# An attention and feed-forward kernel: mask and slopes as contraction rows, one k/v projection, value products by PSUM half, a new order

## What was changed

The mask and the slopes become 40 further contraction rows (64 to 103) of the score matmuls: 32 rows of mask, 4 of slopes and 4 of ones, loaded into kx and qx by DMA, so that the bias matmul of chunk 0 and the bias addition on VectorE fall away. k and v are projected by one matmul group into 128 columns instead of two; the values are turned by VectorE and spread by ScalarE copies into a zeroed block-diagonal tile, which has 64 columns, and the TensorE transposes (turn_v) fall away. A chunk's value products now share one PSUM bank: the eight matmuls of group 0 go to its lower 64 partitions and then the eight of group 1 to its upper 64. The subject matrices of chunks 0 and 1 are selected by a small matmul with a one-hot operand instead of gathers. All eight low parts of the feed-forward weights are made on GpSimd. The loads and the order on every engine are new.

```diff
+GD = KVH * HD
+KROWS = GD + T + 2 * KVH
...
+def score_rows():
+
+    start = 2.0 ** (-2.0 ** (-(np.log2(H) - 3.0)))
+    slopes = np.array([start ** (i + 1) for i in range(H)], np.float32).reshape(REP, KVH)
+    s, g = np.arange(T), np.arange(KVH)
+    k_mask = np.broadcast_to((s[:, None] == s)[:, None, :], (T, KVH, T))
+    k_slope = (g[:, None] == g)[:, :, None] * s.astype(np.float32)
+    k_one = np.broadcast_to((g[:, None] == g)[:, :, None], (KVH, KVH, T))
+    k = np.concatenate([x.astype(np.float32).reshape(-1, KVH * T) for x in (k_mask, k_slope, k_one)])
+    r = np.arange(REP)
+    r = (r % RH) * 2 + r // RH
+    q_mask = np.broadcast_to(np.where(s[:, None] > s, np.float32(MASKED), np.float32(0))[:, None, :], (T, REP, T))
+    q_slope = np.broadcast_to(slopes[r].T[:, :, None], (KVH, REP, T))
+    q_t = -slopes[r].T[:, :, None] * s.astype(np.float32)
+    q = np.concatenate([x.astype(np.float32).reshape(-1, REP * T) for x in (q_mask, q_slope, q_t)])
+    return np.ascontiguousarray(np.stack([k, q], axis=1))
+
+
...
+            def load_wtab():
+                sp.dma_start(wtab[:], w_cond.rearrange("(k n) c d -> (n c) k d", k=2)).then_inc(ld_wtab, 16)
...
+            def load_rows(par):
+                sp.dma_start(kx[GD:KROWS, par].rearrange("p b g s -> p b (g s)"),
+                             rows[:, 0:1, :].to_broadcast([KROWS - GD, CB, P])).then_inc(ld_rows, 16)
+                sp.dma_start(qx[GD:KROWS, par].rearrange("p b r j t -> p b (r j t)"),
+                             rows[:, 1:2, :].to_broadcast([KROWS - GD, CB, P])).then_inc(ld_rows, 16)
...
+            load_index()
+            load_table()
+            load_wo()
+            load_wtab()
+            load_wf(3)
+            load_wf(1)
+            load_wqkv()
+            load_wf(7)
+            load_rows(0)
+            load_x(1)
+            load_rows(1)
+            load_wf(6)
+            load_x(3)
+            load_wf(2)
+            load_bo()
+            load_x(2)
+            load_wf(0)
+            load_wf(5)
+            load_wf(4)
...
+            zero_values()
+            gather2(0)
             gather1(2)
+            gather1(3)
+            gather2(1)
+            gather2(2)
+            low_wo()
             shift(0, 0)
             shift(0, 1)
+            add_bo(0)
             norm(0, 0)
             norm(0, 1)
             low_weights(0)
+            low_weights(1)
             shift(1, 0)
             shift(1, 1)
+            low_weights(2)
+            low_weights(3)
+            norm(1, 0)
+            norm(1, 1)
+            add_bo(1)
+            low_weights(4)
+            low_weights(5)
+            y_low(2)
             low_gated(0)
+            low_qkv()
+            low_weights(6)
             low_gated(1)
             low_gated(2)
+            low_gated(3)
             low_weights(7)
...
+            def v_out(c):
+                act.wait_ge(vt_ready, c + 1)
+                if c == 0:
+                    act.wait_ge(vbd_zeroed, 1)
+                if c > 1:
+                    act.wait_ge(pe_pv, c - 1)
                 for g in range(KVH):
+                    src = GD + T * (g // 2)
+                    last = act.copy(vbd[T * g:T * (g + 1), c % 2, :, g, :], vt[src:src + T, :, g % 2, :])
+                last.then_inc(v_ready, 1)
...
+            def a_out(c):
+                act.wait_ge(pe_pv, c + 1)
                 if c > 1:
                     act.wait_ge(pe_wo, halves(c - 1))
                 dst = a_hi[:] if c > 0 else a_first
+                for k in range(CG):
+                    o = pv_bank(c)[GD * k:GD * (k + 1), :].rearrange("p (b r j t) -> p r j b t", b=GB, r=2, j=RH)
+                    for r2 in range(2):
+                        last = act.copy(dst[GD * r2:GD * (r2 + 1), :, k * GB:(k + 1) * GB, :], o[:, r2])
+                    if c == 0:
+                        last.then_inc(ahi_ready, 1)
+                if c > 0:
+                    last.then_inc(ahi_ready, 1)
...
+            def select(c):
+                dve.wait_ge(ld_idx, 16)
+                dve.wait_ge(ld_tab, 16)
+                for kt in range(2):
+                    last = dve.scalar_tensor_tensor(
+                        out=selected[:, c, kt],
+                        in0=subj[:, c * CB:(c + 1) * CB].unsqueeze(2).to_broadcast([P, CB, T]),
+                        scalar=tab[:, NSEL + kt:NSEL + kt + 1],
+                        in1=same_c.unsqueeze(1).to_broadcast([P, CB, T]), op0=ALU.is_equal, op1=ALU.mult)
+                last.then_inc(sel_ready, 1)
+
+            def spread_selected(c):
+                dve.wait_ge(pe_sel, c + 1)
+                g = slice(c * CG, (c + 1) * CG)
+                dve.tensor_tensor(
+                    w1bd[:, g],
+                    SEL_BANK[c][:, 0:CG * T].rearrange("p (g d) -> p g d", g=CG).unsqueeze(2).to_broadcast([P, CG, GB, T]),
+                    batch_mask.unsqueeze(1).unsqueeze(3).to_broadcast([P, CG, GB, T]), ALU.mult).then_inc(w1_ready, 1)
...
+            def k_out(c):
+                dve.wait_ge(pe_kv, c + 1)
+                if c > 1:
+                    dve.wait_ge(pe_s, (c - 1) * CG)
+                dve.tensor_tensor(
+                    kx[0:GD, c % 2],
+                    bank_kv[0:GD, 0:CT].rearrange("p (b s) -> p b s", b=CB).unsqueeze(2).to_broadcast([GD, CB, KVH, T]),
+                    head_mask[0:GD].unsqueeze(1).unsqueeze(3).to_broadcast([GD, CB, KVH, T]),
+                    ALU.mult).then_inc(kbd_ready, 1)
+
+            def v_turn(c):
+                dve.wait_ge(pe_kv, c + 1)
+                if c > 0:
+                    dve.wait_ge(v_ready, c)
+                dve.transpose(vt[GD:P].rearrange("p b h d -> p (b h d)"), bank_kv[GD:P, 0:CT]).then_inc(vt_ready, 1)
...
-            def low_weights(m):
-                dve.wait_ge(whi_ready, m + 1)
-                dve.tensor_tensor(wf_lo[:, m, :], wf[:, m, :], wf_hi[:, m, :].bitcast(F32),
-                                  ALU.subtract).then_inc(wlo_dve, 1)
...
-                if c > 0:
-                    dve.tensor_tensor(v, v, alibi.unsqueeze(1).to_broadcast([P, GB, P]), ALU.add).then_inc(s_biased, 1)
-                    dve.wait_ge(s_biased, n + 1 - CG)
...
+            def sel_mm(c):
+                pe.wait_ge(sel_ready, c + 1)
+                pe.wait_ge(ld_wtab, 16)
+                for k in range(CG):
+                    for kt in range(2):
+                        last = pe.matmul(SEL_BANK[c][:, k * T:(k + 1) * T],
+                                         selected[:, c, kt, k * GB:(k + 1) * GB, :].rearrange("p b c -> p (b c)"),
+                                         wtab[:, kt, :], start=(kt == 0), stop=(kt == 1))
+                last.then_inc(pe_sel, 1)
...
-            def bias_scores(k):
-
-                pe.wait_ge(alibi_turned, 1)
-                pe.matmul(bank_sp[k][:], ident, alibi_T.unsqueeze(1).to_broadcast([P, GB, P]),
-                          start=True, stop=False, skip_group_check=True)
...
+            def score_mm(c, k):
...
-                                     kbd[:, k * GB + b].rearrange("p g s -> p (g s)"),
-                                     qz[:, k * GB + b].rearrange("p r j t -> p (r j t)"),
-                                     start=(c > 0), stop=True, skip_group_check=True)
+                    last = pe.matmul(score_bank(c, k)[:, b * P:(b + 1) * P],
+                                     kx[0:KROWS, c % 2, k * GB + b].rearrange("p g s -> p (g s)"),
+                                     qx[0:KROWS, c % 2, k * GB + b].rearrange("p r j t -> p (r j t)"),
+                                     start=True, stop=True)
...
-            def turn_v(c, k):
-                pe.wait_ge(vbdT_ready, c + 1)
-                if c * CG + k > 0:
-                    pe.wait_ge(v_ready, c * CG + k)
-                else:
-                    pe.wait_ge(kbd_ready, 1)
-                for b in range(GB):
-                    last = pe.transpose(bank_kv[:, b * P:(b + 1) * P],
-                                        vbdT[:, k * GB + b].rearrange("p g s -> p (g s)"), ident)
-                last.then_inc(pe_vt, 1)
-
-            def pv_mm(c, k):
-                pe.wait_ge(pT_ready, c * CG + k + 1)
-                pe.wait_ge(v_ready, c * CG + k + 1)
-                pe.wait_ge(s_turned, c * CG + k + 1)
-                for b in range(GB):
-                    last = pe.matmul(bank_sp[k][:, b * P:(b + 1) * P], vbd[:, c % 2, k * GB + b, :],
-                                     pT[:, c % 2, k * GB + b, :], start=True, stop=True)
+            def pv_mm(c):
+                pe.wait_ge(pT_ready, (c + 1) * CG)
+                pe.wait_ge(v_ready, c + 1)
+                pe.wait_ge(s_turned, (c + 1) * CG)
+                for k in range(CG):
+                    for b in range(GB):
+                        last = pe.matmul(pv_bank(c)[GD * k:GD * (k + 1), b * P:(b + 1) * P],
+                                         vbd[:, c % 2, k * GB + b].rearrange("p g d -> p (g d)"),
```

(278 more changed lines are left out.)

558 lines of the change are left out of this document (220 added, 338 removed).

## The computation

```python
# x [32, 32, 256]; each batch element picks a 32x32 matrix by its index
y = einsum('bct,bcd->bdt', x, L0_cond_weights[subject]) + side[subject][:, :, None]
q = (y @ Wq)                        # 16 heads of 16
k, v = split(y @ Wkv, 2)            # 4 key/value heads of 16; 4 query heads share one
scores = q k^T / sqrt(16)
scores = where(s <= t, scores + slope[head] * (s - t), -inf)
x = x + softmax(scores) v @ Wo + bo
z = einsum('bct,bcd->bdt', x, L0_cond2_weights[condition])
x = x + (silu(z @ w_gate.T) * (z @ w_up.T)) @ w_down.T     # hidden width 1024
```

## Where the time went without the edit

| | |
|---|---|
| median of 3 runs | 137.56 us (137.19 to 137.65) |
| span of the profiled execution | 136.1 us; no device time of its own is listed beside it |
| PE busy | 127.3 us (94%) |
| DVE (VectorE) busy | 88.3 us (65%) |
| POOL (GpSimd) busy | 76.2 us (56%) |
| ACT (ScalarE) busy | 61.9 us (45%) |
| DMA | 6.74 MB, 4604 packets |

### Its profile

The page is one execution under the profiler, slowest core; times in us unless marked ns, Lnnn a source line. Parts: engine busy times, 40 slices in busy tenths (PEclk is TensorE's granted clock), DMA queues, the critical chain, the costliest instruction groups (busy, mean ns, idle before and its releaser), DMA issues.

```text
span 136.1 us, 2487 instructions
## 1 busy us (share of the span) xinstructions
PE 127.3 (94%) x948; PEld 116.5 (86%) x948; DVE 88.3 (65%) x165; ACT 61.9 (45%) x142; POOL 76.2 (56%) x80
## 2 busy tenths in 40 slices
PE   6979999999994699999999999999999998999992
PEld 2346876989983699999999999999999998999990
DVE  1331599775999979758957658399686835344422
ACT  3011677899521565741563359225444522324310
POOL 4876037999924999882386558203936522323320
PEclk9995999999999999999999999999999999999999
DMA  3559991000000000000001100000020000002002
GB/s 85 198 152 317 378 387 67 5 0 10 2 5 0 0 2 0 14 10 0 0 0 38 44 0 12 0 5 0 0 72 10 0 0 0 7 0 77 0 5 77
DMA packets 4604, 6.74 MB, mean 49 GB/s; under 512 B 752, under 2 KB 3312, under 8 KB 4592
## 3 DMA queue, kind: packets, MB, share of 16 engines
q1 hardware_dynamic: 4080, 6.31, 13.6%
q0 software_dynamic: 512, 0.26, 0.9%
HBM read 5.52 MB, written 1.05 MB: 48 GB/s over the span
## 4 chain that ended last, share of the span: by engine, by line
PE 81%; DVE 9%; DMA 3%; POOL 2%; issue 1%; ACT 1%
PE bank_dn L966 15%; PE bank_gu L799 11%; PE bank_gu L801 11%; PE bank_gu L800 11%; PE bank_sp L885 5%; PE bank_sp L863 4%; DVE wf_lo L587 4%; PE bank_yz L791 3%; PE bank_gu L813 3%; PE bank_qo L813 3%; PE bank_kv L876 2%; DMA wc<-in_w_cond,idx 2%; PE bank_sp L854 2%; PE bank_yz L914 2%; PE bank_yz L966 2%; PE bank_qo L799 2%
## 5 line engine op out<-in xcount | busy, mean ns | idle before, releaser
L799 PE MATMUL bank_gu<-z_hi,wf_hi 128*128 128x256 f32 x128 | 37.5, 293 | 0.7 <-DVE z_lo L638 0.7
L801 PE MATMUL bank_gu<-z_hi,wf_lo 128*128 128x256 f32 x128 | 36.2, 283 | 0.0
L800 PE MATMUL bank_gu<-z_lo,wf_hi 128*128 128x256 f32 x128 | 36.1, 282 | 0.0
L281 POOL TENSOR_TENSOR g_lo<-gated,g_hi 128x256 fp32r<-128x256 f32 x31 | 23.9, 779 | 19.1 <-ACT g_hi L449 19.0
L799 PEld LDWEIGHTS bank_gu<-z_hi,wf_hi 128*128 128x128 f32 x128 | 24.4, 191 | 0.9 <-DVE z_lo L638 0.9
L644 DVE SCALAR_TENSOR_TENSOR silu<-th,bank_gu 128x256 f32<-128x256 f32 x32 | 13.2, 414 | 18.1 <-ACT th L445 18.1
L800 PEld LDWEIGHTS bank_gu<-z_lo,wf_hi 128*128 128x128 f32 x128 | 24.5, 191 | 0.0
L801 PEld LDWEIGHTS bank_gu<-z_hi,wf_lo 128*128 128x128 f32 x128 | 24.4, 191 | 0.0
L449 ACT CAST g_hi<-gated 128x256 fp32r<-128x256 f32 x31 | 12.4, 406 | 20.0 <-DVE gated L649 19.9
L262 POOL TENSOR_TENSOR sc<-sc,mx 128x512 f32<-128x512 f32 x8 | 8.5, 1063 | 22.9 <-DVE mx L599 22.9
L238 POOL DMA_INDIRECT wc<-in_w_cond,idx x16 | 16.3, 1020 | 5.3 <-issue 3.5
(11 more groups left out here) (113 smaller groups left out, 254.9 us busy)
## 6 DMA issues: line engine op xcount, KB each, us to landing
wf<-in_w_ffn SPq DMA_DIRECT2D x8, 384.0 KB, 8.1
out_x<-x SPq DMA_DIRECT2D x3, 256.0 KB, 2.2
x_sb<-in_x SPq DMA_DIRECT2D x2, 256.0 KB, 2.8
wqkv_sb<-in_w_qkv SPq DMA_DIRECT2D x1, 512.0 KB
x_sb<-in_x SPq DMA_DIRECT2D x1, 512.0 KB, 7.8
wc<-in_w_cond,idx POOLq DMA_INDIRECT x16, 5.7
wo_sb<-in_w_o SPq DMA_DIRECT2D x1, 256.0 KB
out_x<-x SPq DMA_DIRECT2D x2, 128.0 KB, 1.8
```

The costliest lines, as they stand in the source:

```text
L281: pool.tensor_tensor(g_lo[:, i % GRING, :], gated[:, i % GRING, :], g_hi[:, i % GRING, :].bitcast(F32), ALU.subtract).then_inc(glo_ready, 1)
L799: pe.matmul(dst, l_hi, r_hi, start=(n == 0), stop=False)
L800: pe.matmul(dst, l_hi, r_lo, start=False, stop=False)
L801: last = pe.matmul(dst, l_lo, r_hi, start=False, stop=(n == len(lhs) - 1))
```

## Forecast, written ahead of the run

TensorE was taken to set the end from about 45 us, waiting before that for chunk 0's softmax chain and VectorE's low weight parts. Start -2.6, work -5.9 and waits -2.3 sum to -10.8, giving 126.8 us, range 122.5 to 132.5.

## Timing with the edit

Run time went down by 3.9%.

The changed kernel takes 132.0 us (131.94 to 132.04), where the kernel before took 137.56 us beside it. The ratio is 0.9605 with a 95% interval of 0.9586 to 0.9623: faster by 4.0%, or 5.6 us. The profiled spans are 136.1 us before and 130.2 us after.

What follows compares the result with a forecast made beforehand.

Steps and rivals of the forecast that it cites:

- an earlier start of the feed-forward part: First feed-forward matmul, behind chunk 0's softmax chain: starts near 28.5 us instead of 31.14, a gain of 2.6 us.
- less TensorE work behind that start: TensorE after the feed-forward start: transposes 2.7, projection passes 1.4 and chunk 1's scores 1.8 go, 5.9 us together.
- fewer waits there: TensorE waits, with four weight parts moved from VectorE to GpSimd: 3.5 us left of 5.8, a gain of 2.3.
- about 4.5 us of TensorE as empty: Kernel before, 31.14 to 45.48 us: TensorE empty about 4.5 us behind 4.89 us of VectorE's weight parts.
- 3.5 us of waits: All TensorE waits in the changed kernel: 3.5 us left where 5.8 stood.
- the limit of the softmax: Chunk 0's first softmax step: limited by GpSimd itself, estimated at 16.8 us instead of 18.53.
- The slower way out: GpSimd falls behind with four more weight parts (7.4 us), softmax queues, start gains nothing: about 141.8 us; slower given 0.06.

## Review

### Why the prediction was right on the direction and too hopeful on the size

The forecast was 126.8 us with a range of 122.5 to 132.5, against 137.56 before; the changed kernel takes 132.0. It put the gain of 10.8 us together from three terms: an earlier start of the feed-forward part (2.6), less TensorE work behind that start (5.9), and fewer waits there (2.3).

- **Main cause: less work on an engine that is almost always full.** The kernel is 5.6 us faster because TensorE has 7.0 us less to do behind the first feed-forward matmul and waits 2.9 us less there, while 4.1 us are lost ahead of it. From the first feed-forward matmul to the last matmul TensorE was busy 98.0 us before and 91.0 after, and that stretch fell from 101.9 to 92.0 us. By the pieces of the two chains the work taken away is six value transposes at 0.44 us (2.7), twelve projection passes at 0.12 (1.4), the scores of chunk 1, now ahead of the stretch (1.8), four matmuls on zeros (0.9), and narrower value products, 1.53 instead of 1.79 us in each of three chunks (0.8), which is 7.6 together where the busy time fell by 7.0. When matmuls that nobody reads were added in place of the transposes and the passes, 3.6 us of TensorE busy time lengthened the stretch by 2.9 us, and the ratio to the kernel before rose from 0.9605 (0.9586 to 0.9623) to 0.9744 (0.9621 to 0.9866). The term of 5.9 us was right but small: it held the value products to cost the same and left out the matmuls on zeros.
- **The waits fell by 2.9 us, but not for the reason given.** TensorE's idle time in that stretch went from 3.9 to 1.0 us, where 2.3 us less had been forecast from moving four weight parts from VectorE to GpSimd. With those four parts back on VectorE the stretch stayed at 92.25 us. The forecast misread the wait: it counted about 4.5 us of TensorE as empty between 31.14 and 45.48 us, where the trace has 3.2 (14.34 us long, 11.17 busy), and put it down to the weight parts, whose 4.89 us were one part that takes 0.94 by itself and stood beside a run of GpSimd products. The wait began 3.2 us after that part's end (39.1 us), while VectorE worked through softmax steps of chunk 1. The new order no longer has chunk 1's scores and softmax between the first feed-forward tiles. That this removed the wait is argued, since the order was not tried alone. Over the whole kernel up to the last matmul, for which the forecast had 3.5 us of waits, TensorE's idle time did not fall: it was 6.1 us before and 6.9 after, since it grew ahead of the start.
- **The start was the step that failed.** It was forecast 2.6 us earlier, at 28.5 us, and came at 35.2, 4.1 us later than before. The forecast took GpSimd, ready near 16.8 us, for the limit of the softmax. GpSimd was ready at 17.36, but idled 4.25 us, because the scores of chunk 0 began at 18.9 us instead of 15.8. Two limits lay side by side there. TensorE ran at half rate from 5.7 to about 17 us: eight passes took 2.01 us that take 0.89 later. And the loads with VectorE's order had the keys ready only at about 18.8; 1.35 us of that came from one product ahead of the keys, which took 1.77 us beside a GpSimd product instead of 0.42. In two runs with edits elsewhere (the four weight parts on VectorE again; matmuls added behind the start) it took 0.44 and 0.41, the keys were ready at 17.1 and 17.3, and the scores, behind TensorE at half rate, began at 18.5 and 18.6 all the same. Lifting the first limit alone (twelve matmuls on zeros instead of six) left the scores at 19.1 and showed no gain (ratio 0.9629, 0.9467 to 0.9791); lifting the second alone (loads in the order of use, two products moved later in VectorE's order) left them at 18.3 and showed none either (ratio 0.9507, 0.9385 to 0.9629, against 0.9605); lifting both put them at 13.95 and the kernel at a ratio of 0.938 (0.9264 to 0.9496). GpSimd was then the limit of the softmax, at 17.36 us, and the first feed-forward matmul came at 33.4, 1.8 us earlier than in the changed kernel.
- **A part of the late start arose behind the softmax.** By the first softmax step 4.8 of the 6.7 us by which the start was missed had arisen (21.61 us instead of 16.8): the 4.25 us of idling, and 0.6 of GpSimd's own. The other 1.9 arose behind it: from that step to the first feed-forward matmul it took 13.6 us, where 11.7 had been forecast and the kernel before took 12.6. TensorE waited 1.2 us there for ScalarE's copies of the attention output; no run isolates this part.
- **The sum.** Of the 9.9 us saved behind the start, 4.1 are given back ahead of it, which leaves 5.8 of the 5.9 us by which the span fell. The forecast was off by the start (6.7 us too hopeful) and made up a part by the two other terms (1.7 us too cautious). That the time lies inside the range, 0.5 us from its end, is in part luck: with these two terms as forecast it would have been about 133.7 us.
- **The slower way out did not happen.** It had GpSimd fall behind with eight weight parts until the kernel took 141.8 us. GpSimd did work without a pause from 30 to 50 us, but behind the first feed-forward matmul TensorE waited at most 0.7 us at a time, and for VectorE.

The Trainium skill, TensorE: Matmul & The Clock Gate, section Part 1: The HAM clock gate, says that "the default state is throttled, and activity releases the throttle". The trace agrees: in two kernels with the same reordered loads, the eight passes of chunk 0's conditional product took 1.16 us on the timeline with twelve matmuls on zeros ahead, and 2.08 with six. Its caveats in the same part call the recorded clock events unreliable; here the clock row reads 1.00 while the passes take twice as long, so the durations decide.

### What to carry to other kernels

When one engine is full over most of the span, split the time at the point where it becomes full: work behind that point counts for most of its length (2.9 of 3.6 us added here), and everything ahead of it is a chain of latencies that has to be followed by itself. In such a chain look for limits that lie side by side before forecasting a gain from one of them: here neither repair alone showed a gain, and both together moved the scores 5 us. An operation that waits for a late load should not stand in an in-order queue ahead of one that the chain needs: here the keys stood behind a product that waited 1.4 us for a gather once TensorE was faster.

### What the runs showed of the hardware

- Matmuls with 64 stationary columns: sixteen passes that fill the lower half of a PSUM bank's partitions and then the upper half took 1.53 us, and 1.05 us when the halves alternate, with the same instructions. With 128 columns they took 1.79. The Trainium skill, TensorEngine Tiling (Array Packing), section Key Properties, says that "Different tiles can execute LdWeights and Matmul in parallel"; the trace agrees, but only when neighbours in the order lie in different halves.
- A VectorE product with two SBUF inputs, 0.42 us by itself, took 2.57 us while GpSimd made two weight parts back to back. Timelines of the kernel with reordered loads and twelve matmuls on zeros:

```profile
23.91 2.57 DVE L650 TENSOR_TENSOR w2bd<-wc,tab 128x256 f32<-128x256 f32 x1
26.40 0.41 DVE L650 TENSOR_TENSOR w1bd<-wc,tab 128x256 f32<-128x256 f32 x1
```

```profile
22.61 3.58 POOL L322 TENSOR_TENSOR wf_lo<-wf,wf_hi 128x768 fp32r<-128x768 f32 x2
```

  The long one ends (26.48 us) just behind GpSimd's second part (26.19 us, 22.61 + 3.58). In the kernel before, a VectorE weight part that takes 0.94 us by itself took 4.97, from 34.17 to 39.14 us, while GpSimd ran products until 38.31. The Trainium skill, SBUF — State Buffer, section SBUF: two separate sides, calls the port pair that VectorE and GpSimd share an exclusive lock; the trace agrees, and VectorE did not get in between two GpSimd instructions.
- From 9.8 to 16.3 us, when by the order of the loads the extra contraction rows were on their way, the 16 DMA engines were at least 90% busy and moved 205 and 220 GB/s in the two slices of the page, where the kernel before moved 317 to 387 GB/s in slices of the same share. That the short rows of these loads are the reason was not tried.
